# Axial attention: images written out on two engines, and the next image's first passes moved into the last column turn

## What was changed

TensorE and VectorE have their loop over images 1 to 7 written out, so that each instruction stands once for each image and waits on constants instead of registers; ScalarE and GpSimd keep their loops. The first two q, k, v passes of the next image (two of the four quarters of its first step) stand in the last column turn, one ahead of the second group's transposes and one ahead of its application. For that the column stage's banks are exchanged, so that banks 0 and 1 hold energies, and are free in the last turn. VectorE's bias additions for these two passes move into its last turn.

```diff
-        e_bank, pt_bank, oh_bank = (bank[5], bank[4]), (bank[6], bank[0]), (bank[7], bank[1])
+        e_bank, pt_bank, oh_bank = (bank[0], bank[1]), (bank[6], bank[4]), (bank[7], bank[5])
...
                 for p in range(PAIRS):
-                    if later(b) and not lag and p == 1:
+                    if later(b) and not lag and p == 2:
                         for k in range(2):
-                            pe.wait_ge(s_added[k], s_due[k])
-                    qkv(b, s, p)
+                            pe.wait_ge(s_added[k], b * TURNS + 1)
+                    if not (later(b) and not lag and p < 2):
+                        qkv(b, s, p)
...
-                pe.reg_add(pt_due[k], pt_due[k], 3)
...
-            def apply_cols(i, k):
-
-                pe.wait_ge(pt_ready[k], pt_due[k])
-                pe.wait_ge(s_added[k], s_due[k])
-                pe.reg_add(s_due[k], s_due[k], 1)
+            def apply_cols(b, i, k):
+
+                pe.wait_ge(pt_ready[k], 3 * (b * TURNS + i + 1) + 1)
+                pe.wait_ge(s_added[k], b * TURNS + i + 1)
...
+                    if not more and b < B - 1:
+                        qkv(b + 1, 0, 0)
                     probs_t(b, i, 1)
-                    apply_cols(i, 0)
+                    apply_cols(b, i, 0)
                     if more:
                         energies(b, i + 1, 1)
+                    elif b < B - 1:
+                        qkv(b + 1, 0, 1)
...
-                    apply_cols(i, 1)
+                    apply_cols(b, i, 1)
...
             image(0, False)
-            with pe.Fori(1, B) as b:
+            for b in range(1, B):
                 image(b, True)
...
+            def biased(b, s, p):
+
+                t = b * STEPS + s
+                dve.wait_ge(qkv_done, t * PAIRS + p + 2)
+                nc.vector.tensor_tensor(QK[:, :, bass.ds(s * ROWS + 2 * p, 2), :],
+                                        bank[p % 2][:, 0:6 * D].rearrange("p (r q d) -> p q r d", r=2, q=3)[:, 0:2],
+                                        bias2, ALU.add).then_inc(qk_kept, 1)
...
+                    if not (b > 0 and not lag and p < 2):
+                        biased(b, s, p)
...
-                for k in range(2):
-                    add_s(b, TURNS - 1, k)
+                add_s(b, TURNS - 1, 0)
+                if b < B - 1:
+                    for p in range(2):
+                        biased(b + 1, 0, p)
+                add_s(b, TURNS - 1, 1)
...
             image(0, False)
-            with dve.Fori(1, B) as b:
+            for b in range(1, B):
                 image(b, True)
```

More of the change, by code:

```diff
@@ L360, in _ @@
         def _(pe):
[L364 to L368, removed]
             def project(b, s, o, end=False):
@@ L403, in exps_t @@
                 pe.wait_ge(v_norm, t + 2)
-                pe.reg_add(bd_due, bd_due, 2)
                 for m in range(PAIRS // 2):
@@ L411, in apply_rows @@
                 t = b * STEPS + s
-                pe.wait_ge(bd_ready, bd_due)
+                pe.wait_ge(bd_ready, 2 * (t + 1) + 1)
                 pe.wait_ge(v_stored, t + 2)
```

## The computation

```python
qkv = jnp.einsum('bchw,oc->bohw', x, qkv_w) + qkv_b[None, :, None, None]
q, k, v = jnp.split(qkv, 3, axis=1)
energy_h = jnp.einsum('bqhw,bkhw->bwqk', q, k)
attn_h = jax.nn.softmax(energy_h, axis=-1)
out_h = jnp.einsum('bwqk,bkhw->bqhw', attn_h, v)
energy_v = jnp.einsum('bqhw,bkhw->bhqk', q, k)
attn_v = jax.nn.softmax(energy_v, axis=-1)
out_v = jnp.einsum('bhqk,bkhw->bqhw', attn_v, v)
out = gamma * (out_h + out_v)
out = jnp.einsum('bchw,oc->bohw', out, out_w) + out_b[None, :, None, None]
return out + x
```

## Baseline

| | |
|---|---|
| median of 3 runs | 2885.77 us (2882.7 to 2886.7) |
| profiled execution, its own time | 2883.44 us |
| span of the profile | 2881.3 us |
| mean granted TensorE clock | 0.972 |
| TensorE busy (matmul) | 2622.9 us, 91% |
| VectorE busy | 1458.0 us, 51% |
| ScalarE busy | 807.7 us, 28% |
| GpSimd busy | 533.3 us, 19% |
| HBM, read and written | 280 GB/s over the span |

### One profiled run, no edit

How to read it: one execution, slowest core, us unless ns; L and a number is a source line. 1 busy time by engine, 2 the same in 40 slices (tenths; PEclk the granted TensorE clock), 3 DMA queues, 4 the chain that set the end, 5 groups by cost and what they waited for, 6 DMA issues and landing times.

```text
span 2881.3 us, 61925 instructions
## 1 busy us (share of the span) xinstructions
PE 2622.9 (91%) x21504; PEld 2394.8 (83%) x21504; DVE 1458.0 (51%) x2443; ACT 807.7 (28%) x1921; POOL 533.3 (19%) x609
## 2 busy tenths in 40 slices
PE   8998999989999899988999999998899989999863
PEld 7997999869998799977989788997899879998642
DVE  2226444564446544465444744448344574446762
ACT  1225222342223322243222422225222242223410
POOL 0001121121212211121111211112112221121330
PEclk9999999999999999999999999999999999999986
DMA  6550799869998699986999769997799868996899
GB/s 215 162 162 29 262 330 323 276 229 308 316 325 278 208 331 321 324 273 228 327 326 315 250 228 320 323 323 249 255 314 324 303 235 285 323 323 230 316 385 386
DMA packets 284163, 809.77 MB, mean 281 GB/s; under 512 B 20992, under 2 KB 21632, under 8 KB 283904
## 3 DMA queue, kind: packets, MB, share of 16 engines
q1 hardware_dynamic: 148736, 537.66, 51.4%
q10 hardware_dynamic: 135168, 268.45, 30.1%
HBM read 537.59 MB, written 268.44 MB: 280 GB/s over the span
## 4 chain that ended last, share of the span: by engine, by line
PE 42%; DMA 24%; issue 22%; DVE 5%; POOL 2%; ACT 1%; SPq 1%; POOLq 0%; DVEq 0%; ACTq 0%
PE psum L395 26%; DMA out<-x 17%; PE psum L380 8%; DMA x<-x 6%; DVE x L713 3%; PE psum L416 2%; POOL pr L321 1%; PE psum L450 1%; PE psum L505 1%; DMA out<-QK 1%; POOL s_hl L297 1%; PE psum L486 1%; PE psum L443 1%; SPq L212 1%; PE psum L406 1%
## 5 line engine op out<-in xcount | busy, mean ns | idle before, releaser
L395 PE MATMUL psum<-wqkv,x 128*128 128x192 f32 x8192 | 1433.6, 331 | 38.0 <-issue 24.3
L395 PEld LDWEIGHTS psum<-wqkv,x 128*128 128x128 f32 x8192 | 1361.4, 192 | 69.8 <-issue 39.1
L713 DVE SCALAR_TENSOR_TENSOR x<-psum,bias_o,x 128x1024 f32<-128x1024 f32 x480 | 615.6, 1284 | 308.5 <-DMA x<-x 168.0
L741 DVE TENSOR_TENSOR QK<-psum,bias_qkv 128x256 f32 (+1 forms) x512 | 217.1, 424 | 792.5 <-PE psum L395 792.2
L380 PE MATMUL psum<-s_hl,wo_hi 128*128 128x512 f32 (+1 forms) x1024 | 472.1, 461 | 131.1 <-DVE x L713 103.0
L598 ACT ACTIVATE pt<-psum 128x128 f32<-128x128 f32 x512 | 141.8, 277 | 1236.9 <-DVE QK L741 1235.5
L380 PE MATMUL psum<-s_hl,wo_lo 128*128 128x512 f32 (+1 forms) x1024 | 417.1, 407 | 0.0
L380 PEld LDWEIGHTS psum<-s_hl,wo_hi 128*128 128x128 f32 x1024 | 200.9, 196 | 198.7 <-DVE x L713 125.2
L276 POOL TENSOR_TENSOR pr<-pr,rs 128x256 f32<-128x256 f32 x128 | 78.5, 613 | 1364.4 <-DVE rs L725 1364.4
L297 POOL TENSOR_TENSOR s_hl<-S_late,s_hl (+1 forms) x182 | 231.6, 1273 | 288.7 <-ACT s_hl L576 244.6
L380 PEld LDWEIGHTS psum<-s_hl,wo_lo 128*128 128x128 f32 x1024 | 201.9, 197 | 24.2
(11 more groups left out here) (40 smaller groups left out, 1741.9 us busy)
## 6 DMA issues: line engine op xcount, KB each, us to landing
x<-x ACTq DMA_DIRECT2D x256, 1024.0 KB, 7.7
x<-x SPq DMA_DIRECT2D x480, 512.0 KB, 6.3
out<-x SPq DMA_DIRECT2D x480, 512.0 KB, 7.0
QK<-x SPq DMA_DIRECT2D x32, 512.0 KB, 9.2
out<-QK SPq DMA_DIRECT2D x32, 512.0 KB, 9.4
wqkv<-wqkv_t SPq DMA_DIRECT2D x1, 384.0 KB, 6.1
V<-wo_t SPq DMA_DIRECT2D x2, 128.0 KB, 8.7
bias_qkv<-qkv_b SPq DMA_DIRECT2D x1, 64.0 KB, 6.9
```

Of the source, the lines that this page charges most:

```text
L395: last = nc.tensor.matmul(bank[p % 2][:, r * 3 * D:(r + 1) * 3 * D], x1[slot][:, k, at:at + W], wqkv[:, k, :], start=(k == 0), stop=(k == ...
L713: nc.vector.scalar_tensor_tensor(out=x_in, in0=ps.rearrange("p a n -> p (a n)"), scalar=bias_o[:, o:o + 1], in1=x_in, op0=ALU.add, op1=ALU ...
L741: nc.vector.tensor_tensor(QK[:, :, bass.ds(s * ROWS + 2 * p, 2), :], bank[p % 2][:, 0:6 * D].rearrange("p (r q d) -> p q r d", r=2, q=3)[: ...
```

## Measured

The kernel now needs 1.5% less time.

The changed kernel takes 2843.44 us (median of 4 runs, 2836.5 to 2846.04) against 2886.23 us before (4 runs), a ratio of 0.9848 with a 95% interval of 0.9827 to 0.987. The ratios here are taken over all runs of both kernels and differ a little from the quotient of the two medians. The span of its profiled execution is 2839.8 us, 41.5 us less than before; its own time is 2841.98 us.

The account below looks back on a forecast made before the run. TensorE was taken to bound the kernel at the seam between images. Removing six jumps (33 to 37 us) and moving two passes (some 5 us) was to bring 2886.23 us to 2846 us, range 2831 to 2862.

Parts of the forecast that it names:

- six such jumps: TensorE's seams between images: writing the images out removes six jumps back, 33 to 37 us, all on the path.
- The moved passes: Last column turn: two passes fill TensorE's waits of 1.15 and 0.34 us; 0.5 to 1 us at seven seams, some 5 us.
- The reason given: Last turn: ScalarE's last copy, delayed 2.6 us and followed by a jump like TensorE's, frees the banks only near 984 us.
- That the gain would be kept: Row stages: the first projection starts the chain of transfers and additions of x, earlier by what the seam saves.
- The way to the other side: VectorE's inner loops: 42 entries at 1 us each, transfers absorbing the seams; ends near 2928 us; chance of slower 0.04.

## Review

### Why the prediction was right

2846 us was forecast, in a range of 2831 to 2862 us, and 2843.4 us were measured.

**The main cause is the jump back at the end of TensorE's loop over images: without it the seams between images are 37.0 us shorter, of 40.9 us for the whole change.** A seam is the stretch on TensorE from the first transposes of an image's last column turn to the first transpose of v of the next image. The forecast took 33 to 37 us for six such jumps, from the difference between a seam with a jump and the one behind image 0, which never had one. That term was right: over the six seams the difference is 33.8 us. With the images written out on TensorE and VectorE and nothing moved, the kernel had a ratio of 0.9853 (0.9803 to 0.9902) to the kernel before, as the whole change (0.9848), and its seams were 37.0 us shorter. With TensorE alone written out the ratio was 0.9864 (0.9814 to 0.9914): VectorE's jump, 18.7 us in six places, ran beside TensorE's passes nearly everywhere and made the six seams behind it about 1 us longer in sum.

What a jump takes is not only the stop. TensorE stood still for 3.0 to 4.8 us, 24.3 us in six places, and behind the stop the granted clock was at 0.50, so that four passes took 12.10 us in place of 10.67 in the seam looked at. The forecast took the difference between whole seams, which holds both parts in one number, and that is why the sum came out.

The Trainium skill ("Runtime: NRT & Kernel Launch", section "Instruction fetch mechanics") states that "Branching breaks sequential prefetch": a taken branch to a target outside the two pages that the engine holds has to fetch the target's page by DMA before the engine goes on. By that rule the stop belongs to the jump and goes when the images are written out; the trace agrees, with stops of 3.0 to 4.8 us in the six seams with a jump, each with a 16 KB packet of code starting inside it, and none of these stops where the images are written out.

**The moved passes** were put at some 5 us, 0.5 to 1 us a seam. Their part in the seams is 3.9 us (104.2 us with the images written out alone, 100.3 us with the whole change), so the size was about right, though the times can't show it: 2834.91 us with the images written out alone, in another session, against 2843.44 us. The reason given was wrong in one step, so that the size came out right is partly luck. The forecast had ScalarE's copies delayed by a pass of 2.6 us and then ScalarE's own jump, as long as TensorE's (4.05 us), hold the banks until about when two passes behind the turn would have ended. In the trace of the seam behind image 2 the last copy comes 1.27 us later in the turn than before, and ScalarE keeps the first v 1.67 us after it (967.22 to 968.89 us; 0.9 to 2.8 us over the seven seams), in time for the third pass. That pass waits 0.84 us for VectorE's last addition to S instead, and there had been little to fill: waits of 1.15 and 0.34 us in the last turn.

The move depends on the writing out. With the passes moved and the loop kept for images 1 to 6 the ratio was 1.0032 (1.0006 to 1.0057): TensorE's stop grew to 6.6 to 7.5 us at each of five jumps, and the seams summed to 141.4 us as before (141.2). It was not the load of x started just ahead of the jump: with that load put behind the jump TensorE still stopped for 5.95 to 7.28 us. In all ten of these stops two 16 KB packets of code start one after the other, where five of the six stops before have one. Why a second is needed there stays open.

**That the gain would be kept** through the row stages, whose projections wait for transfers, was right. The wait for VectorE's additions of x is 101.6 us after and 103.0 us before, and an image between seams takes 326.6 us against 326.5 us. These numbers fit the forecast's argument that the chain of transfers starts with the first projection and moves forward with the seam; it was not tested by itself.

**The way to the other side**, stops at the entries of VectorE's inner loops in the written-out program at 1 us each, did not show: idle time of VectorE with the label "issue" was 22.4 us before, 20.0 us of it behind its own jump back, and 0.4 us after, and the images between seams did not get longer.

### What to carry to other kernels

The jump back over a long loop body cost TensorE a stop of 3.0 to 4.8 us here, and slower matmuls behind it; look for idle time labelled "issue" ahead of the first instruction of the loop, once for each turn of the loop. If one turn stands ahead of the loop, its seam prices the jump, stop and slow start together. Write out the engine that stands bare at that place and leave the loops of engines whose stop runs beside another's work (VectorE's, about 1 us in all here); filling the waits around the jump before it is gone gained nothing here.

### What the runs showed of the hardware that was not expected

The length of the stop is not a constant of the jump: on TensorE 3.0 to 4.8 us in the kernel before, and 5.95 to 7.5 us with two passes moved ahead of it, whether or not a load ran beside it. In the kernel before, 4.55 us came with the DMA engines 5% busy and 3.01 us with them 55% busy. What the stops go with is the arrival of code: TensorE resumed 1.2 to 2.2 us after the last 16 KB packet of its instruction queue had ended, and the dearer stops hold two such packets, the second starting 3.1 to 4.0 us after the first. VectorE's stop was shorter when the load came later: 5.15 us with the DMA engines about 80% busy and 2.69 us with them quiet, and in sum 23.5 us against 14.0 us in five places.
